# First recurrence by pairs of steps: bias written into PSUM by ScalarE, inputs turned by DMA three pairs ahead, one weight piece per eight steps

## The chip, the cores and the metric

One Trainium2 chip, one core of it. The metric is the device time of one execution in microseconds. The kernel before was run three times: 1013.06, 1014.47 and 1014.63 us, median 1014.47.

## The reference, cut to what matters

Two layers work on x of 64 sequences, 64 steps and 256 features. Each layer is a recurrence over the steps and then a feed-forward block, both with the residual added. The change is in the recurrence of the first layer, an LSTM with 256 hidden units:

```python
xW = jnp.einsum('ntd,dg->ntg', x, Wx) + b
def step(carry, xw_t):
    prev_h, prev_c = carry
    a = xw_t + prev_h @ Wh
    i = sigmoid(a[:, :H]); f = sigmoid(a[:, H:2*H]); o = sigmoid(a[:, 2*H:3*H]); g = tanh(a[:, 3*H:])
    next_c = f * prev_c + i * g
    next_h = o * jnp.tanh(next_c)
    return ((next_h, next_c), next_h)
x = x + ffn0(lstm(x, cond))       # ffn0: weights and activations fake-quantized, scales are global maxima
x = x + moe1(rnn(x, cond))        # a tanh recurrence, then top-2 routing over 8 experts and a shared one
```

The first feed-forward block needs the greatest absolute value of all hidden states before it can start, so the LSTM stands alone at the front of the kernel.

## The kernel before, in words

Everything is written as one program per engine, with semaphores between them; the order on each engine is written out by hand. Precision is kept by splitting each float32 operand into a high and a low float16 part, so that a product takes three matmuls: high by high, low weight by high, high weight by low. Values are held transposed, features on partitions: hidden state and inputs are 128 partitions by 2 halves (`k`) by 64 sequences.

**The LSTM** has 8 gate slots of 128 rows (two each for i, f, g, o, put in the order of `GATE_ORDER`). A step on TensorE has a state part (`h_part`, L525 to L540) and an input part (`x_part`, L509 to L523). Both have 8 slots by 2 halves by 3 products, 48 matmuls of 64 columns (one column a sequence), each with its own weight load. The state part does slots 0 to 5 first (24 matmuls on the high half of h, a wait for the low half, 12 more) and signals `ifg_done`; then the two slots of o. The input part of the next step is issued behind the state part of this one, into the other of two PSUM parities. It begins with two matmuls of a 16-row bias operand (L513, L514: 384 and 128 columns) that start the accumulation.

ScalarE then applies tanh to i, f and g together (L905, sigmoids by way of tanh), to o (L907), and to the new cell (L909). VectorE multiplies (L1202, 256 wide: both f by cell and i by g), adds them to the cell (L1205), makes the high half of h (L1210), h itself (L1212), its low half (L1216) and its maximum (L1217). The state part of the next step waits for the high half.

**The inputs** come two steps at a time: a tile of `xn` holds steps 2j and 2j+1 on 128 partitions. GpSimd copies a tile to a staging slot (L424), TensorE turns it with two float32 transposes into PSUM (L502), ScalarE takes the high half (L901) and VectorE the low half (L1176). A turn of the loop (`lstm_turn`) is four steps: two tiles.

**Weight pieces.** The feed-forward weights are quantized and transposed inside the loop, one of nine pieces per turn from turn 1 to 9: VectorE reduces, scales and takes reciprocals behind step 0 (L1228 to L1233), multiplies behind steps 1 and 2 (L1236, L1243), TensorE turns four blocks at the end of the turn (L559), ScalarE (L920) and VectorE (L1248) split the result. Before turn 1, VectorE waits for all three weight tensors (L1254).

**Loads** are all issued from SP's queue at the start without a wait: the condition, x in five chunks (tiles 0-1, 2-5, 6-11, 12-19, 20-31) around Wx and Wh, the three weight tensors of the block (L314 to L317), and the small tensors of the second layer. After the LSTM comes `greatest` (L1261) with its passage through TensorE, the quantization of h (L942) and the first feed-forward pass (L600).

## Time and profile before

| | |
|---|---|
| median of three runs | 1014.47 us |
| the profiled execution | 1012.93 us, span 1011.2 us |
| TensorE matmul busy | 893.1 us, 88% of the span, mean granted clock 0.958 |
| VectorE, ScalarE, GpSimd busy | 647.9, 472.4, 239.0 us |
| the chain that ended last | TensorE 73%, VectorE 8%, issue 7%, ScalarE 6% |
| of it, LSTM lines L523, L539 | 10% and 9% of the span |

The span is the time from the first to the last instruction on the core; the execution's own time is 1.7 us more. The chain of waits is followed back from the last instruction. The LSTM runs from the first matmul of the input part at 13.9 us to the last step's maximum at 245.3 us, 23% of the span; the profile shows nothing of another stage in that stretch but the work on weight pieces.

### The profile page before, as it was taken

Reading aid. Unit: us, or ns where it says so; the run is one execution under the profiler, and the core shown is the slowest. Engines: PE = TensorE matmul, PEld = TensorE weight load, DVE = VectorE, ACT = ScalarE, POOL = GpSimd, SP = SyncE. Lnnn points to the kernel's source line nnn. Section 1 sums busy time; section 2 is a strip of 40 time slices with the busy share of each in tenths; the row PEclk is TensorE's granted clock in tenths of the full one; section 3 lists DMA queues with packets and bytes.
Section 4 is the critical chain, followed back from the end, with each engine's and each line's share of the span. In section 5 each row is a group of like instructions: output and inputs, shape, how many; then the busy total and the mean of one; then the engine's idle time right before and its main releaser. Section 6 shows DMA issues by size and latency. Waiting matters only on the chain.

```text
span 1011.2 us, 33810 instructions
## 1 busy us (share of the span) xinstructions
PE 893.1 (88%) x12502; PEld 672.5 (67%) x12503; DVE 647.9 (64%) x1506; ACT 472.4 (47%) x805; POOL 239.0 (24%) x211
## 2 busy tenths in 40 slices
PE   4899999997998777799789889999994999999992
PEld 3899999996444333244578756666663888888881
DVE  5477776556643999799765466666674555565551
ACT  3233333334543999588555555555551333333330
POOL 1000000000000000000000014444436666656554
PEclk9899999998999899999799989999996999999996
DMA  9500000000000000000001323343434777777763
GB/s 232 143 0 0 0 0 2 1 0 2 0 0 1 1 0 0 0 1 0 1 2 42 101 62 109 117 109 130 131 98 111 139 105 107 101 100 103 98 85 42
DMA packets 87219, 57.51 MB, mean 57 GB/s; under 512 B 56049, under 2 KB 81028, under 8 KB 87174
## 3 DMA queue, kind: packets, MB, share of 16 engines
q1 hardware_dynamic: 71278, 33.61, 15.3%
q0 software_dynamic: 15856, 23.27, 12.4%
q8 instruction: 31, 0.51, 0.2%
q14 instruction: 14, 0.11, 0.0%
q10 hardware_dynamic: 40, 0.01, 0.0%
HBM read 19.19 MB, written 28.27 MB: 47 GB/s over the span
## 4 chain that ended last, share of the span: by engine, by line
PE 73%; DVE 8%; issue 7%; ACT 6%; DMA 2%; POOL 1%; DVEq 1%; SPq 0%; POOLq 0%; ACTq 0%
PE ps L600 11%; PE ps L839 10%; PE ps L523 10%; PE ps L856 9%; PE ps L539 9%; PE ps L626 5%; PE ps L684 4%; PE ps L778 4%; PE ps L742 3%; DVE maxes L1317 2%; PE ps L513 2%; DVE big L1337 2%; ACT big L968 1%; ACT tmp L965 1%; PE ps L676 1%
## 5 line engine op out<-in xcount | busy, mean ns | idle before, releaser
L474 POOL DMA_INDIRECT out<-tmp,wt_l x78 | 126.0, 1615 | 82.3 <-issue 52.6
L1106 ACT ACTIVATE tmp<-ps,b_t 128x256 f32<-128x256 f32 x156 | 65.5, 471 | 158.8 <-PE ps L839 158.8
L600 PE MATMUL ps<-xh,wt_h 128*128 (+1 forms) x288 | 112.0, 389 | 30.4 <-DVE maxes L1317 22.4
L839 PE MATMUL ps<-xl,big 128*128 128x256 f16 x936 | 111.2, 276 | 9.4 <-DMA xl<-rows 8.2
L600 PE MATMUL ps<-xh,wt_l 128*128 (+1 forms) x288 | 111.6, 387 | 0.0
L600 PE MATMUL ps<-xl,wt_h 128*128 (+1 forms) x288 | 111.2, 386 | 0.0
L1317 DVE TENSOR_REDUCE maxes<-big x72 | 87.7, 1220 | 35.5 <-ACT big L957 28.7
L856 PE MATMUL ps<-big,xl 128*128 x936 | 108.4, 273 | 0.0
L839 PEld LDWEIGHTS ps<-xl,big 128*128 x936 | 91.9, 99 | 23.9 <-issue 12.2
L523 PEld LDWEIGHTS ps<-big 128*128 128x128 f16 x3072 | 95.3, 99 | 17.8 <-issue 17.8
L523 PE MATMUL ps<-big 128*128 128x64 f16 x3072 | 103.2, 195 | 3.7 <-issue 3.7
L436 POOL DMA_INDIRECT rows<-wt_h,row_j x64 | 75.2, 1175 | 128.4 <-ACT wt_h L1057 75.2
L539 PE MATMUL ps<-big 128*128 128x64 f16 x3072 | 102.8, 194 | 1.1 <-issue 1.1
L539 PEld LDWEIGHTS ps<-big 128*128 128x128 f16 x3072 | 97.2, 99 | 2.4 <-issue 1.3
L856 PEld LDWEIGHTS ps<-big,xl 128*128 128x128 f16 x936 | 91.6, 98 | 10.6
L428 POOL MEMSET wt_l<- 128x532 f16 x1 | 0.5, 541 | 346.2 <-PE ps L626 346.2
L905 ACT ACTIVATE big<-ps 128x384 f32<-128x384 f32 x64 | 31.4, 491 | 101.1 <-PE ps L539 101.1
L600 PEld LDWEIGHTS ps<-xh,wt_h 128*128 128x128 f16 x288 | 28.6, 99 | 74.0 <-DVE maxes L1317 25.8
L1601 DVE CAST xl<-tmp 128x512 f16<-128x512 f32 x78 | 33.7, 432 | 66.7 <-ACT tmp L1106 66.4
L626 PE MATMUL ps<-wt_h,big 128*128 128x256 f16 x384 | 68.6, 281 | 8.4 <-DVE big L1378 8.4
L424 POOL COPY tmp<-xn 128x256 f32 x30 | 14.0, 467 | 197.7 <-PE ps L502 190.8
L1603 DVE TENSOR_TENSOR xl<-tmp,xl 128x512 f16<-128x512 f32 x78 | 54.0, 693 | 2.7
(240 smaller groups left out, 1730.6 us busy)
## 6 DMA issues: line engine op xcount, KB each, us to landing
tmp<-in_L_ffn_rw SPq DMA_DIRECT2D x16, 512.0 KB, 4.4
out<-xn SPq DMA_DIRECT2D x16, 256.0 KB, 5.3
rows<-wt_l POOLq DMA_DIRECT2D x1, 1862.0 KB, 9.2
xn<-in_x SPq DMA_DIRECT2D x2, 768.0 KB, 16.8
out<-tmp,wt_l POOLq DMA_INDIRECT x78, 3.9
big<-in_L_cond_Wx SPq DMA_DIRECT2D x1, 1024.0 KB, 5.7
big<-in_L_cond_Wh SPq DMA_DIRECT2D x1, 1024.0 KB, 8.0
xn<-in_x SPq DMA_DIRECT2D x2, 512.0 KB, 13.2
```

The costliest lines, as they stand in the source:

```text
L436: pool.indirect_dma_start(rows_dram[:, :], bass.IndirectOffsetOnAxis(index, 0), src, None, bounds_check=E * REGION - 1, oob_is_err=False). ...
L474: pool.indirect_dma_start(out[:, :], bass.IndirectOffsetOnAxis(dst_i[:, at:at + 1], 0), yr[u][:, h * D:(h + 1) * D], None, bounds_check=T ...
L523: pe.matmul(o, w[:, cols], v, start=False, stop=False, skip_group_check=True)
L539: mm = pe.matmul(o, w[:, cols], v, start=False, stop=low == 1, skip_group_check=True)
L600: mm = pe.matmul(o, w[:, piece, k * P:(k + 1) * P], r[x][:, k, :, :], start=n == 0, stop=n == 5)
L626: mm = pe.matmul(ps[:, j, h * D:(h + 1) * D], big16[:, ds(at, P)], w[:, pieces, cols], start=it == 0 and h == 0 and w is wt_h and x == 0, ...
L684: mm = pe.matmul(ps[:, 6, o * N:(o + 1) * N], w[:, cols], (lo if low else hi)(k), start=False, stop=last and low == 1, skip_group_check=True)
L839: mm = pe.matmul(ps[:, 2 * (u % 2) + ht // 2, (ht % 2) * UROWS:(ht % 2 + 1) * UROWS], big16[:, ds(e * EXP + low * 1024 + k * H1 + ht * P, P)],
L856: mm = pe.matmul(ps[:, 6 + u % 2, h * D:(h + 1) * D], h1r[u % 2][:, at:at + P], big16[:, ds(e * EXP + 2048 + wp * 1024 + ht * D, D)], star ...
L1106: ins = act.activation(hfr[u % 2][:, ht * UROWS:(ht + 1) * UROWS], ps[:, 2 * (u % 2) + b, (ht % 2) * UROWS:(ht % 2 + 1) * UROWS], ACT.Gelu ...
L1317: return dve.tensor_reduce(out_, in_, AX.X, ALU.max, apply_absolute_value=True)
L1603: dve.tensor_tensor(lo, hfr[u % 2][:, cols], hi, ALU.subtract).then_inc(u_lo, 1)
```

## The change

The LSTM is regrouped; nothing behind it is touched except that the maximum is taken over 32 columns and not 64.

- **Input part by pairs.** One input part now serves two steps: 48 matmuls of 128 columns in place of twice 48 of 64. Each slot holds its two steps side by side; three PSUM banks a parity (f; i and g; o) in place of two. Half of a pair's input part (slots 0 to 3) is issued behind the state part of the even step of the pair before, the other half behind that of the odd step.
- **Bias.** The bias matmuls run once at the start (128-wide selectors), ScalarE copies the result to `bias_rows` and from then on writes it into PSUM ahead of each pair: o behind even steps (256 columns), f and i, g behind odd ones (256 and 512 columns). The matmuls then only accumulate.
- **State part.** The order is f and most of i, g on the high half (20 matmuls), the wait for the low half, f low (4, then `f_done`), the rest of i, g (12, then `ig_done`), o (12). f comes first in `GATE_ORDER`. ScalarE takes f alone (128 columns), then i and g (256), then o; VectorE makes f by cell and i by g in two instructions of 128.
- **Inputs.** No GpSimd copy and no transposes on TensorE: ScalarE writes the high half and VectorE the low half from `xn` (float16, 128 by 256 each) three pairs ahead, and SP issues a DMA transpose (128 by 512 float16) into a ring of four.
- **Turns of eight steps**, one piece in each of turns 1 to 5 and two in each of turns 6 and 7, the last one's split behind the last step. The maximum of h is taken per pair, 256 wide.
- **SP's queue** now holds the 32 transposes in order between the loads, each behind a wait for its low half; the later x chunks and the block's weights are issued between the first ones, the small tensors of layer 1 behind the last.

The diff, cut to its core:

```diff
-GATE_ORDER = [0, 1, 2, 3, 6, 7, 4, 5]
+GATE_ORDER = [2, 3, 0, 1, 6, 7, 4, 5]
+XRING = 4
+AHEAD = XRING - 1
+STEPS = 2 * XRING
+LATE = PIECES // 2 - 4
+PIECE_AT = {1: ((0, 2, 4, 4, 5, 6),), 2: ((0, 1, 2, 3, 3, 4), (4, 5, 6, 7, 7, 8))}
...
+            def turn_x(j):
+                sp.wait_ge(x_low, j + 1)
+                if j >= XRING:
+                    sp.wait_ge(x_used, j - XRING + 1)
+                sp.dma_start_transpose(xt[:, j % XRING, :, :, :].rearrange("p h k c -> p (h k) c"),
+                                       xs[:, j % XRING, :, :].rearrange("p h d -> p (h d)")
+                                       ).then_inc(x_turned[j % XRING], 16)
+            load_x(1)
+            turn_x(0)
+            turn_x(1)
+            load_x(2)
+            turn_x(2)
+            turn_x(3)
+            load_x(3)
+            turn_x(4)
+            load_x(4)
+            sp.dma_start(wn[:, 0:IT, :], a["L0_ffn_w_gate"]...).then_inc(d_ffn[0], 16)
+            turn_x(5)
+            sp.dma_start(wn[:, IT:2 * IT, :], a["L0_ffn_w_up"]...).then_inc(d_ffn[1], 16)
+            turn_x(6)
             sp.dma_start(wn[:, 2 * IT:3 * IT, :]..., a["L0_ffn_w_down"]...).then_inc(d_ffn[2], 16)
+            for j in range(7, TILES):
+                turn_x(j)
...
+            def x_part(slot, par, half):
+                for s in range(4 * half, 4 * half + 4):
+                    g = GATE_ORDER[s]
+                    for k in range(KD):
+                        cols = slice(k * GATES + g * P, k * GATES + (g + 1) * P)
+                        for w, h in ((wx_h, 0), (wx_l, 0), (wx_h, 1)):
+                            mm = pe.matmul(gate_ps(par, s), w[:, cols], xt[:, slot, h, k, :], start=False, stop=False,
+                                           skip_group_check=True)
...
+                pe.wait_ge(h_hi, t + 1)
+                products(f, 0)
+                products(ig[:6], 0)
+                pe.wait_ge(h_lo, t + 1)
+                products(f, 1).then_inc(f_done, 1)
+                products(ig[6:], 0)
+                products(ig, 1).then_inc(ig_done, 1)
+                products(o, 0)
+                products(o, 1).then_inc(o_done, 1)
...
+            def lstm_turn(i, pieces, last=False):            # ScalarE
+                for r in range(STEPS):
+                    q = r // 2
+                    lstm_step(STEPS * i + r, r % 2, q % 2)
+                    if r % 2 == 0 and not (last and q == XRING - 1):
+                        preset((q + 1) % 2, 4, 6, 8, o_preset)
+                    if r % 2 == 1 and not (last and q >= XRING - 2):
+                        act.activation(ps[:, q % 2, 0:2 * P], bias_rows[:, 0:2 * P], ACT.Copy)
+                        preset(q % 2, 2, 2, 6, fig_preset)
+                    if r % 2 == 0 and not (last and q >= 1):
+                        x_up(XRING * i + q + AHEAD, (q + AHEAD) % XRING, i + (q + AHEAD) // XRING)
...
+            x_down(2, 2)                                     # VectorE
+            lstm_turn(0, ())
+            dve.wait_ge(d_ffn[0], 16)
+            dve.wait_ge(d_ffn[1], 16)
+            with dve.Fori(1, 1 + LATE) as i:
+                lstm_turn(i, (i - 1,))
+            dve.wait_ge(d_ffn[2], 16)
+            lstm_turn(6, (LATE, LATE + 1))
+            lstm_turn(7, (LATE + 2, LATE + 3), True)
```

In `PIECE_AT` the numbers of a piece are the steps of the turn behind which come: the reduction and scales, the first product, the second product, TensorE's transposes, ScalarE's copy, VectorE's low half.

## Rows read from the trace of the kernel before

**Rows 1.** Timeline of two steps: start, us, engine, line, operation, [idle before <-releaser]

```profile
191.44 1.56 PE L539 MATMUL ps<-big 128*128 128x64 f16 x48
...
192.69 0.49 ACT L905 ACTIVATE big<-ps 128x384 f32<-128x384 f32 x1 [1.86 <-PE ps L539]
...
193.21 0.42 DVE L1202 SCALAR_TENSOR_TENSOR cstate<-big 128x256 f32<-128x256 f32 x1 [1.24 <-ACT big L905]
...
193.67 0.29 DVE L1205 SCALAR_TENSOR_TENSOR big<-cstate 128x128 f32<-128x128 f32 x1
...
193.99 0.31 ACT L909 ACTIVATE big<-big 128x128 f32<-128x128 f32 x1 [0.65 <-DVE big L1205]
...
194.33 0.29 DVE L1210 SCALAR_TENSOR_TENSOR big<-big 128x128 f16<-128x128 f32 x1 [0.38 <-ACT big L909]
...
194.68 1.57 PE L539 MATMUL ps<-big 128*128 128x64 f16 x48
...
194.95 0.29 DVE L1216 TENSOR_TENSOR big<-big 128x128 f16<-128x128 f16 x1
...
196.19 0.33 PE L513 MATMUL ps<-tmp 16*128 16x384 f16 x1
...
196.51 1.57 PE L523 MATMUL ps<-big 128*128 128x64 f16 x48
...
197.92 0.41 PE L502 MATMUL ps<-ident,tmp 128*128 128x128 f32 x2
...
198.17 1.56 PE L539 MATMUL ps<-big 128*128 128x64 f16 x48
```

**Rows 2.** Groups by line, 0 to 300 us: count, busy us, mean ns, idle before

```profile
L907 ACT ACTIVATE big<-ps 128x128 f32<-128x128 f32 x64 | 17.4, 271 | 0.1
...
L901 ACT ACTIVATE big<-ps 128x256 f16<-128x256 f32 x32 | 11.7, 367 | 0.0
...
L1176 DVE TENSOR_TENSOR big<-ps,big 128x256 f16<-128x256 f32 x32 | 13.3, 415 | 0.0
...
L1248 DVE SCALAR_TENSOR_TENSOR wt_l<-ps,wt_h 128x512 f32 x9 | 6.2, 692 | 6.8 <-ACT wt_h L920 6.8
```

**Rows 3.** Timeline of a step with work on a weight piece

```profile
99.08 0.67 DVE L1228 TENSOR_REDUCE blk_s<-big 128x16 f32 x1
...
100.17 0.36 DVE L1202 SCALAR_TENSOR_TENSOR cstate<-big 128x256 f32<-128x256 f32 x1
...
108.07 0.63 PE L559 MATMUL ps<-ident,big 128*128 128x128 f32 x4
```

**Rows 4.** Timeline of the start: first input part, first state part, a weight load's issue

```profile
13.90 2.74 PE L523 MATMUL ps<-big 128*128 128x64 f16 x48
...
16.91 2.41 PE L539 MATMUL ps<-big 128*128 128x64 f16 x48
...
16.19 4.11 SPq L314 DMA_DIRECT2D big<-in_L_ffn_w_gate  x1
```

**Rows 5.** TensorE after its first stall; window: engines busy, clock, DMA share, GB/s

```profile
26.62 1.81 PE L523 MATMUL ps<-big 128*128 128x64 f16 x31 [3.12 <-issue]
...
26.00:28.00 2.00, 1.38 (x27) 1.38 (x27) 0.00 (x0) 0.00 (x0) 0.00 (x0) 0.50 1.12 207
```

**Rows 6.** Timeline in the routing stage: two matmuls of 128 columns a row

```profile
644.55 0.28 PE L768 MATMUL ps<-ident,xh 128*128 128x128 f16 x2
...
644.66 0.28 PE L768 MATMUL ps<-ident,xl 128*128 128x128 f16 x2
```

**Rows 7.** Timeline of the last stage: first crossbar transpose and its first reader

```profile
777.26 1.42 SPq L363 DMA_TRANSPOSE xl<-rows  x1
...
781.73 8.01 PE L839 MATMUL ps<-xl,big 128*128 128x256 f16 x48 [8.22 <-DMA xl<-rows]
```

**Rows 8.** Timeline: state part of the last step

```profile
241.67 1.57 PE L539 MATMUL ps<-big 128*128 128x64 f16 x48
```

**Rows 9.** Window in the second recurrence, columns as in rows 5

```profile
600.00:620.00 20.00, 18.78 (x263) 12.95 (x261) 13.44 (x44) 9.72 (x18) 9.47 (x8) 1.00 0.38 108
```

More of the change, by code:

```diff
@@ L402, in _ @@
             n += 1
-            pool.wait_ge(d_x[0], 32)
-            for slot in range(2):
-                pool.tensor_copy(xs[:, slot, :], xn[:, slot, :]).then_inc(x_staged, 1)
             step(pool.memset(before[:, :, :], 1.0))
@@ L497, in _, with gate_ps @@
             mm.then_inc(cond_t, 1)
-            def x_transpose(j, slot):
-                pe.wait_ge(x_staged, j + 1)
-                for k in range(KD):
-                    mm = pe.transpose(ps[:, 4 + slot, k * P:(k + 1) * P], xs[:, slot, k * P:(k + 1) * P], ident[:, :])
-                mm.then_inc(x_tr, 1)
-            def gate_ps(u, s):
-                return ps[:, u, s * N:(s + 1) * N] if s < 6 else ps[:, 2 + u, (s - 6) * N:(s - 5) * N]
-            def x_part(u, slot, wait):
-                if wait is not None:
-                    pe.wait_ge(xt_lo, wait)
-                pe.matmul(ps[:, u, 0:6 * N], brow0, sel0[:, 0:6 * N], start=True, stop=False, skip_group_check=True)
-                pe.matmul(ps[:, 2 + u, 0:2 * N], brow0, sel0[:, 6 * N:8 * N], start=True, stop=False,
-                          skip_group_check=True)
-                for s, g in enumerate(GATE_ORDER):
-                    o = gate_ps(u, s)
+            def gate_ps(par, s):
+                bank, at = (0, s) if s < 2 else (2, s - 2) if s < 6 else (4, s - 6)
+                return ps[:, bank + par, at * P:(at + 1) * P]
@@ L562, in _, with h_part, products @@
-            x_transpose(0, 0)
+                        for w, h in ((wx_h, 0), (wx_l, 0), (wx_h, 1)):
+                            mm = pe.matmul(gate_ps(par, s), w[:, cols], xt[:, slot, h, k, :], start=False, stop=False,
+                                           skip_group_check=True)
+                if half:
+                    mm.then_inc(x_used, 1)
+            def h_part(t, u, par):
+                def products(pairs, low):
+                    for s, k in pairs:
+                        g = GATE_ORDER[s]
+                        cols = slice(k * GATES + g * P, k * GATES + (g + 1) * P)
+                        for w in ((wh_h,) if low else (wh_h, wh_l)):
+                            mm = pe.matmul(gate_ps(par, s)[:, u * N:(u + 1) * N], w[:, cols], hb[:, u, low, k * N:(k + 1) * N],
+                                           start=False, stop=low == 1, skip_group_check=True)
+                    return mm
+                f, ig, o = ([(s, k) for s in slots for k in range(KD)] for slots in (range(2), range(2, 6), range(6, 8)))
+                pe.wait_ge(h_hi, t + 1)
+                products(f, 0)
[6 more added lines that the diff above has]
+                products(o, 1).then_inc(o_done, 1)
@@ new lines, in lstm_turn @@
+            def lstm_turn(i, pieces, last):
+                for r in range(STEPS):
+                    q, u = r // 2, r % 2
+                    h_part(STEPS * i + r, u, q % 2)
+                    if not (last and q == XRING - 1):
+                        n = (q + 1) % XRING
+                        if u == 0:
+                            pe.wait_ge(x_turned[n], 16 * i + 16 * (1 + (q + 1) // XRING))
+                        pe.wait_ge(o_preset if u else fig_preset, XRING * i + q + 1)
+                        x_part(n, n % 2, u)
+                    for n, w in enumerate(pieces):
+                        if r != PIECE_AT[len(pieces)][n][3]:
+                            continue
+                        pe.wait_ge(wq_step, 5 * w + 5)
+                        for c in range(4):
+                            mm = pe.transpose(ps[:, 6, c * P:(c + 1) * P], wd[:, c * P:(c + 1) * P], ident[:, :])
+                        mm.then_inc(w_tr, 1)
@@ new lines, in preset @@
+            def preset(par, bank, s0, s1, done):
+                act.activation(ps[:, bank + par, 0:(s1 - s0) * P], bias_rows[:, s0 * P:s1 * P], ACT.Copy).then_inc(done, 1)
+            def lstm_turn(i, pieces, last=False):
+                for r in range(STEPS):
+                    q = r // 2
[7 more added lines that the diff above has]
+                        x_up(XRING * i + q + AHEAD, (q + AHEAD) % XRING, i + (q + AHEAD) // XRING)
+                    for n, w in enumerate(pieces):
+                        if r != PIECE_AT[len(pieces)][n][4]:
+                            continue
+                        act.wait_ge(w_tr, w + 1)
+                        act.activation(wt_h[:, ds(2 * w, 2), :], ps[:, 6, :].rearrange("p (q c) -> p q c", q=2), ACT.Copy,
+                                       scale=WS).then_inc(wt_hi_done, 1)
@@ L923, in _ @@
+            act.wait_ge(d_x[0], 32)
+            x_up(0, 0, 0)
+            x_up(1, 1, 0)
             act.wait_ge(d_wx, 16)
```

261 lines of the change are left out of this document (116 added, 145 removed).

## The prediction

> **What bounds the kernel now.** The page's slices come first: TensorE is at nine tenths or more through the whole LSTM, so the question is whether its work or the loop through the other engines sets the pace. The groups by line say what an instruction costs, not this; the timeline of two steps does [rows 1]. Follow first the loop of data. State part at 191.44, tanh of i, f, g at 192.69 (1.25 later: 36 of 48 matmuls, then the last one's own length), products at 193.21, cell at 193.67, its tanh at 193.99, the high half of h at 194.33, next state part at 194.68: 1.25 + 0.52 + 0.46 + 0.32 + 0.34 + 0.35 = 3.24 us. Then TensorE's own work: state part 194.68 to 196.19 (1.51), bias matmuls to 196.51 (0.32), input part to 197.92 (1.41), two float32 transposes to 198.17 (0.25, every other step). That is 3.24 and 3.49, a pair 6.73. Each piece of work begins where the one before it ends: TensorE has no gap, and the data loop is just as long. Both have to be cut for a gain, and the smaller cut counts.
>
> The change does cut both. What was 6.73 a pair must be worked out anew as the longer of two loops.
>
> **TensorE's loop after.** 48 matmuls of 64 columns start 0.0293 apart (1.41 / 48), so the state part is 1.41; the extra 0.1 of the 1.51 and the 0.32 are the change from 128-row to 16-row operands and back, and go with the bias matmuls. Half an input part is 24 matmuls of 128 columns. The nearest rows have two such matmuls, each with its own weight load, 0.11 apart [rows 2]: 0.0555 each, 1.33 a step. Transposes: none. In all 1.41 + 1.33 = 2.74 against 3.37 before.
>
> The Trainium skill ("TensorE: Matmul & The Clock Gate", section Back-to-back issue gap) speaks against this: in a stream of weight loads and matmuls it gives about 81 ns a matmul of 128 columns; by that estimate the half would be 1.94, the step 3.35. The trace does not agree: its rows at 55.5 ns have the same pairing [rows 2].
>
> **The data loop after.** i and g are again complete behind the 36th matmul: 1.25. The tanh is 256 wide; ScalarE took 0.367 for 256 from PSUM [rows 3] and 0.49 for 384 [rows 1]: 0.38, and 0.03 to VectorE as before. The product of i and g is 128 wide, 0.29 as the cell's is, and 0.04: 0.33 for 0.46. The rest stays: 0.32 + 0.34 + 0.35. Sum 3.00. The wait for the low half now comes behind 20 matmuls (0.59), before behind 24. Its subtraction starts 0.27 behind the state part's start and ends at 0.56 [rows 1], 0.06 more to TensorE: 0.62, so 0.03 is lost: **3.03 a step**, TensorE idle for 0.26 of it. f's tanh (0.271 [rows 3]) starts at about 0.93 and ends at 1.20, its product by 1.52, ahead of i and g at 1.69. Bounds: 2.95 if the strided reads cost nothing and the wait is met, 3.24 if f's tanh and product hold up the ones behind them as much as they shorten them. I take 3.03, for every term has a row.
>
> What hides the rest: ScalarE's bias copies and high halves (0.37 for 256; for 512 I estimate 0.6, from 0.37 for 256 and 0.49 for 384) fall between the cell's tanh at 2.35 and f's of the next step at 3.96, in odd steps 0.9 of work, in even 0.6. VectorE's odd steps carry the pair's maximum and the low half of an input, 0.415 each for 256 [rows 3], starting about 0.33 apart behind the low half of h: done at 1.2, when f's tanh is. That cover is thin, nothing more fits there.
>
> 63 steps: 31.5 pairs by (6.73 - 6.06) = **-21.2 us**.
>
> **Weight pieces.** Before, a piece costs TensorE its four transposes, 0.45 (0.63 less the tail of a lone matmul [rows 4]); VectorE's 0.67 reduction and the two small ones push the product from behind its tanh by 1.09 from the reduction's start [rows 4], which the next transposes hid. Nine times 0.45 = 4.05. After, VectorE is in the loop. The reduction behind an even step ends the chain at 1.57, f's product 1.90: 0.2 late. The transposes pass TensorE's slack by 0.19. A turn with one piece: 0.4, five times 2.0. Turns with two put a product of 0.69 (as long as L1248, of the same size [rows 3]) behind an odd step (0.4 late, twice), and the low half of one piece ahead of the reduction of the next (0.83 late): 2.2, and 1.7 in turn 7, which has less input work. 5.9 in all: **+1.9**.
>
> **The start.** The first input part began at 13.90 and the first state part at 16.91 [rows 5]. Now the first input must go through ScalarE, VectorE and a DMA transpose that SP issues behind the second x chunk, that is behind 0.25 + 2 + 0.5 MB, at a queue rate of 207 GB/s [rows 6] some 13 to 14 us, and 1 to 2 of its own: 16.0. Then the whole pair's part, 48 matmuls of 128 columns at the low clock first: 48 of 64 took 2.74 there [rows 5], that is 0.057 each, 128 columns 0.11; mostly cold, 4.6 us. First state part at 20.6: **+3.7** (bounds +1.5 and +7).
>
> From 16.91 to 241.67, the last step's state part [rows 5, 7], are 224.8; 212.0 are 31.5 pairs and 4.05 the pieces, so 8.7 were lost in the first steps: a stall of 3.12 without a releaser while the queues were full, and the clock at 0.50 behind it [rows 6]. This goes in part, since the loads are now spread out. A new one comes: before step 8 VectorE waits for the second weight tensor, which SP issues only behind the transpose of tile 5 and behind 2.25 MB of x and weights that follow tile 4. Issued from about 35 us on, 3 MB at 207 GB/s end at 49.5; step 8's first product is due at 20.6 + 24.2 + 1.2 = 46. So 3.5 us of wait, some 2.5 at the low clock after it (TensorE fell to half after a gap of 3.1), 1.5 of stalls of the old kind: 7.5 for 8.7, **-1.2** (bounds -6.7 and +6). One weight tensor alone occupies SP for 4.11 [rows 5]; a transpose behind it waits that long too, and tile 5 is the one near its due time.
>
> **The tail.** VectorE's low half of the last piece, 0.69 [rows 3], now stands between the last maximum and `greatest`: **+0.6**. The second layer's small loads move behind the 32nd transpose (behind step 58, about 200 us); they are wanted only after the last step, 241.67 before [rows 7]: nothing. GpSimd's copies were idle cover anyway: nothing.
>
> **The transposes in steady state.** A tile's low half is written at 1.2 in the even step after its pair; its input part begins two steps later at 1.4, so 6.3 us for SP's wait, issue and transfer. The only crossbar transposes here are of twice the size and from DRAM: issued at 777.26, read at 781.73 [rows 8], at most 4.5. From SBUF none is shown. From both sides: 2.5 (half the bytes) to 9 (twice as slow); I take under 6.3, hence nothing.
>
> **The sum.** -21.2 + 1.9 + 3.7 - 1.2 + 0.6 = -16.2. The profiled execution had 1012.93 us (span 1011.2 and 1.7 around it): 996.7. It lies 1.5 under the median of the runs, so the median should be **998**.
>
> **Rivals.**
> *The start is smooth.* Loads spread out mean no long stall and no fall of the clock: 5 to 7 less, 992. For it: full queues stood behind the old stall. Against: the wait for the second weight tensor. 0.10.
> *The data loop is not shortened* (3.24). Two tanhs and two products in a row cost what the narrow ones save; TensorE's relief is worth only the transposes: 0.13 by 63 = 8.2 of 21.2. 1010. Against it: f's pair has 0.17 to spare. 0.10.
> *The transposes come late.* Place: the input part behind the even step. Each pair then lasts as long as low half to landing, less 0.2. It decides from 6.3 us on; the gain is spent at a pair 0.51 longer, 6.8 us. At 9 us: 8.8 a pair, 86 us more, 1084; at 7.2, 1013 + 14 = 1027. For it: small descriptors from SBUF and one queue in order; against: [rows 8]. 0.10.
> *Matmuls of 128 columns don't keep pace with their weight loads.* From 0.066 each ((3.03 - 1.44) / 24) TensorE is the bound, from 0.077 the gain is spent; at half as slow again as the rows, 0.083, a step is 3.43, 25 us more: 1023. Against: [rows 2]. 0.03. The Trainium skill's rule above is of this kind; by its 81 ns the estimate would be 1020.
> *The clock falls with the new idle share* (0.26 of 3.03). TensorE busy 18.78 of 20 us in the other recurrence kept it at 1.00 [rows 9], so with 9% idle I give it 0.02; at half clock a step would be over 5 us.
>
> **How the numbers follow.** The forecast has 0.65: 0.60 for the sum within its start's bounds (990 to 1006), 0.05 for a start so slow that it ends near the old time. A measurement here tells 0.2%, 2 us, from no change. Faster: 0.60 + 0.10 + most of the second rival 0.10 + 0.01 = 0.81; same 0.05; slower 0.14. The range leaves out the late transposes, the slow matmuls and the clock: from the smooth start with a quicker loop (985) to the unshortened loop with a slow start (1012).
>
> **What would show it.** Right: state parts 3.0 apart, 6.06 a pair; x matmuls 0.0555 apart; tanh of i and g about 0.38; TensorE idle before state parts, released by VectorE; first state part near 20.6. Wrong: idle before input parts released by a DMA (late transposes), input parts of 1.9, f's product ending after the tanh of i and g, many waits of ScalarE for a transpose's slot, or TensorE's releaser at step 8 more than 5 us late.

## The result, and the profile after

The changed kernel takes 1006.35 us, the median of five runs (1003.4 to 1008.02), beside 1013.96 us (1011.8 to 1014.63) for the kernel before on the same chip. The ratio is 0.9927, with a 95% interval from 0.9906 to 0.9949: faster by 7.6 us. The forecast was 998 us, 16 less than before. The profiled execution had 1003.4 us.

One remark on names. The prediction counts the groups of rows in the order in which it comes to them, and the headings run otherwise: what it calls rows 2, 3, 4, 5, 6, 7 and 8 stands under Rows 6, 2, 3, 4, 5, 8 and 7. From here on the numbers are those of the headings.

The page of the changed kernel (its span is 1001.7 us), the line of the chain by engine; then TensorE's two groups of the LSTM (busy, mean ns | idle before them and what ended most of it):

```profile
PE 59%; DVE 17%; ACT 9%; issue 8%; DMA 3%; POOL 1%; DVEq 1%; SPq 1%; ACTq 0%; POOLq 0%
...
L547 PE MATMUL ps<-big 128*128 128x64 f16 x3072 | 102.6, 194 | 19.4 <-DVE big L1266 16.7
...
L535 PE MATMUL ps<-tmp,big 128*128 128x128 f16 x1536 | 98.6, 222 | 0.0
```

The chain by engine gave TensorE 73% before and gives it 59% now, VectorE 17% for 8%. The loop of data, through all three engines, has taken the place of TensorE's work. L547 is the state part, and it now waits for VectorE's high half of h (L1266); L535 is the input part, which waits for nothing.

A step in the steady loop, from the timeline of the changed kernel (start, us, engine, line, operation, [idle before <- releaser]):

```profile
113.36 0.28 DVE L1268 SCALAR_TENSOR_TENSOR big<-big 128x128 f32 x1
...
113.50 1.61 PE L547 MATMUL ps<-big 128*128 128x64 f16 x48 [0.17 <-DVE big L1266]
113.77 0.29 DVE L1272 TENSOR_TENSOR big<-big 128x128 f16<-128x128 f16 x1
...
114.79 0.38 ACT L929 ACTIVATE big<-ps 128x256 f32<-128x256 f32 x1
...
114.94 1.50 PE L535 MATMUL ps<-tmp,big 128*128 128x128 f16 x24
...
115.28 0.29 DVE L1258 SCALAR_TENSOR_TENSOR cstate<-big 128x128 f32<-128x128 f32 x1 [0.23 <-ACT big L929]
115.60 0.29 DVE L1261 SCALAR_TENSOR_TENSOR big<-cstate 128x128 f32<-128x128 f32 x1
115.93 0.31 ACT L935 ACTIVATE big<-big 128x128 f32<-128x128 f32 x1 [0.51 <-DVE big L1261]
...
116.27 0.29 DVE L1266 SCALAR_TENSOR_TENSOR big<-big 128x128 f16<-128x128 f32 x1 [0.38 <-ACT big L935]
...
116.62 1.61 PE L547 MATMUL ps<-big 128*128 128x64 f16 x48 [0.17 <-DVE big L1266]
```

Read it as [rows 1] were read. From the state part at 113.50 to the tanh of i and g at 114.79 are 1.29, to the product of i and g at 115.28 0.49, to the sum 0.32, to its tanh 0.33, to the high half 0.34, to the next state part 0.35: 3.12. TensorE has worked for 2.94 of these and then idles 0.17 until VectorE releases it. Before, a pair took 6.73 and a step 3.24 or 3.49. The input part of 24 matmuls takes 1.50; without the last one's own 0.22 that is 23 starts in 1.28, or 0.0556 each, as [rows 6] had it.

Behind the fifth step of a turn with a weight piece:

```profile
119.39 0.29 DVE L1266 SCALAR_TENSOR_TENSOR big<-big 128x128 f16<-128x128 f32 x1 [0.38 <-ACT big L935]
...
120.22 0.68 DVE L1301 TENSOR_TENSOR big<-big,blk_s 128x512 f32<-128x512 int16 x1
...
120.96 0.66 PE L578 MATMUL ps<-ident,big 128*128 128x128 f32 x4 [1.39 <-DVE big L1301]
...
121.45 1.56 PE L547 MATMUL ps<-big 128*128 128x64 f16 x48
```

The high half of h is made at 119.39, so the state part could have begun at 119.74. Ahead of it in TensorE's order stand the four transposes of the piece (L578), and these wait until VectorE has made the second product (L1301), at 120.90. The state part begins at 121.45. The waits between the start and 245 us have a row for it, five times in turns 1 to 5 (us in total, times, longest):

```profile
PE ps L578 <- DVE big L1301: 7.0, 5, 1.4
```

The start, the stall in the eighth step, and the wait for the second weight tensor; then three windows (engines busy with counts, TensorE's clock, share and rate of the DMA):

```profile
14.41 4.28 PE L535 MATMUL ps<-tmp,big 128*128 128x128 f16 x48
...
18.53 1.56 PE L547 MATMUL ps<-big 128*128 128x64 f16 x48
```

```profile
40.14 1.46 PE L547 MATMUL ps<-big 128*128 128x64 f16 x44 [0.17 <-DVE big L1266]
...
44.37 0.29 PE L547 MATMUL ps<-big 128*128 128x64 f16 x4 [2.78 <-issue]
...
51.59 0.29 DVE L1254 SCALAR_TENSOR_TENSOR cstate<-big 128x128 f32<-128x128 f32 x1 [4.91 <-DMA big<-in_L_ffn_w_up]
```

```profile
42.00:44.00 2.00, 0.00 (x0) 0.00 (x0) 0.47 (x2) 0.00 (x0) 0.00 (x0) 1.00 1.09 200
46.00:48.00 2.00, 2.00 (x32) 2.00 (x31) 0.69 (x3) 0.00 (x0) 0.00 (x0) 0.50 1.15 214
80.00:230.00 150.00, 134.99 (x3272) 127.54 (x3269) 108.60 (x360) 89.09 (x275) 0.00 (x0) 1.00 0.12 24
```

TensorE stops after 44 of 48 matmuls for 2.78 us with no releaser ("issue"), at a DMA share of 1.09; the granted clock is 0.50 behind it (1.2 GHz, the lower of its two levels), and then VectorE waits 4.91 us for `w_up`. Between one high half of h and the next, these two steps take 5.41 and 7.71 us where 3.09 is the rule: 2.3 and 4.6 are lost. In the long stretch the clock stays at 1.00 although TensorE is busy for 135.0 of 150 us only.

The transposes (L326: duration of the issue, then the time to landing, min/median/max), and the end of the LSTM:

```profile
L326 SPq DMA_TRANSPOSE tmp<-tmp x32: 1189/1191/2293, 6.8 to 218.0; - x32
...
DMA to landing us min/median/max: 2.4/2.5/9.3
```

```profile
233.16 1.57 PE L547 MATMUL ps<-big 128*128 128x64 f16 x48 [1.51 <-DVE big L1266]
...
237.56 0.18 DVE L1323 TENSOR_REDUCE colmax<-maxes 128x1 f32<-128x32 f32 x1
```

### The profile page after: what moved, and what is told of

Its sections match the earlier page's. It is cut to its first block, busy times and chain, and to the rows that moved or that the text cites. A ratio compares the mean times of both kernels' runs of the same rounds, so it can differ in the third digit from the quotient of the medians.

```text
span 1001.7 us, 30420 instructions
## 1 busy us (share of the span) xinstructions
PE 861.4 (86%) x10780; PEld 649.3 (65%) x10781; DVE 656.3 (66%) x1538; ACT 522.7 (52%) x963; POOL 224.0 (22%) x179
## 4 chain that ended last, share of the span: by engine, by line
PE 59%; DVE 17%; ACT 9%; issue 8%; DMA 3%; POOL 1%; DVEq 1%; SPq 1%; ACTq 0%; POOLq 0%
PE ps L621 11%; PE ps L860 11%; PE ps L877 10%; PE ps L547 6%; PE ps L647 5%; PE ps L705 4%; PE ps L799 4%; PE ps L763 3%; DVE maxes L1377 2%; ACT big L935 2%; DVE cstate L1258 2%; DVE big L1261 2%; ACT big L929 2%; DVE big L1397 2%; DVE big L1266 2%
## 5 line engine op out<-in xcount | busy, mean ns | idle before, releaser
L547 PE MATMUL ps<-big 128*128 128x64 f16 x3072 | 102.6, 194 | 19.4 <-DVE big L1266 16.7
L547 PEld LDWEIGHTS ps<-big 128*128 128x128 f16 x3072 | 95.8, 98 | 28.8 <-DVE big L1266 25.9
L535 PE MATMUL ps<-tmp,big 128*128 128x128 f16 x1536 | 98.6, 222 | 0.0
L535 PEld LDWEIGHTS ps<-tmp,big 128*128 128x128 f16 x1536 | 89.1, 99 | 0.6 <-DMA tmp<-tmp 0.6
L647 PE MATMUL ps<-wt_l,big 128*128 128x256 f16 x192 | 53.8, 280 | 0.0
L799 PE MATMUL ps<-big 128*128 128x256 f16 x384 | 48.3, 278 | 5.6 <-DVE big L1508 5.6
```

The lines of the kernel that those rows point to most:

```text
L535: mm = pe.matmul(gate_ps(par, s), w[:, cols], xt[:, slot, h, k, :], start=False, stop=False, skip_group_check=True)
L547: mm = pe.matmul(gate_ps(par, s)[:, u * N:(u + 1) * N], w[:, cols], hb[:, u, low, k * N:(k + 1) * N], start=False, stop=low == 1, skip_gro ...
L647: mm = pe.matmul(ps[:, j, h * D:(h + 1) * D], big16[:, ds(at, P)], w[:, pieces, cols], start=it == 0 and h == 0 and w is wt_h and x == 0, ...
L799: pe.matmul(ps[:, 4 + tt // 2, (tt % 2) * D:(tt % 2 + 1) * D], h1(hp, ht)[:, tt * P:(tt + 1) * P], big16[:, at:at + D], start=n == 0 and t ...
```

## The experiments

Each ratio is to the kernel before on the same chip. e0 to e3 ran together, then e4 to e7, e8 and e9, e10 alone, e11 and e12. e6, e7, e9 and e10 were run once; the five runs of the changed kernel lie between 1003.4 and 1008.0, so what those four show is read from their steps more than from their time. The length of a step is taken between two high halves of h.

### e0_after_again: the changed kernel once more

No edit.

> The changed kernel once more, as the measure for the three others on the same chip: 1003 to 1008 us, steps of 3.12 and, once in each of turns 1 to 5, of 4.91.

1006.26 us, ratio 0.9933 (0.9919 to 0.9947). This is the base for what follows.

### e1_piece5: the piece's transposes one step later

```diff
-PIECE_AT = {1: ((0, 2, 4, 4, 5, 6),), ...
+PIECE_AT = {1: ((0, 2, 4, 5, 5, 6),), ...
```

> The changed kernel, with TensorE's transposes of a single piece put behind step 5 and not step 4 of the turn (PIECE_AT for one piece: 0, 2, 4, 5, 5, 6). Theory: in turns 1 to 5 TensorE waits behind step 4 for the second product, which VectorE makes only behind the low half of that same step; a step of 4.91 instead of 3.12 comes of it, five times. Then those five steps fall to 3.1 to 3.3 and the kernel gets 8 to 9 us faster than the changed one (about 997 to 998). Rival, the transposes themselves and not the wait cost the time: the same 1.8 us appear behind step 5, and the time stays at 1006.

998.76 us, ratio 0.9866 (0.9849 to 0.9884), 7.5 less than the base. Timeline of the same stretch:

```profile
118.79 0.68 DVE L1301 TENSOR_TENSOR big<-big,blk_s 128x512 f32<-128x512 int16 x1
...
121.10 0.61 PE L578 MATMUL ps<-ident,big 128*128 128x128 f32 x4
```

The second product now ends at 119.47, 1.6 ahead of the transposes at 121.10, and these follow the input part without a wait. The step of 4.91 has become 3.24, in each of turns 2 to 5. In turn 1, 5.17 became 3.50; another step there takes 4.30, with TensorE still slow behind the first turn (24 matmuls in 2.75 us for 1.50), and e0 has steps of 3.97 and 4.14 at that place. It was the wait, not the transposes.

### e2_load_late: VectorE waits for the second weight tensor ahead of turn 4

```diff
             dve.wait_ge(d_ffn[0], 16)
+            with dve.Fori(1, 4) as i:
+                lstm_turn(i, (i - 1,))
             dve.wait_ge(d_ffn[1], 16)
-            with dve.Fori(1, 1 + LATE) as i:
+            with dve.Fori(4, 1 + LATE) as i:
```

> The changed kernel, but VectorE waits for the second weight tensor ahead of turn 4, where its first piece is due, and not ahead of turn 1. Theory: the 4.9 us of VectorE before step 8 are this wait; with it the interval before step 8 falls from 7.7 to between 3.1 and 4.6 and the kernel gets 3 to 4 us faster. Rival, full queues hold something else as long (the input of that pair, or instructions): less than 1 us.

1003.43 us, ratio 0.991 (0.9895 to 0.9924), 2.8 less, a little under the 3 to 4 expected. TensorE's stop in the eighth step:

```profile
46.60 0.29 PE L547 MATMUL ps<-big 128*128 128x64 f16 x4 [3.87 <-issue]
```

VectorE's wait is gone: from the eighth high half to the next are 4.94 us, in the changed kernel 7.71. TensorE's stop is still there, so it does not come of that wait; the profile names nothing behind it. It is 3.87 long here and 2.78 in the changed kernel's profile, but 1.71 in that of e0, which is the same kernel: its length differs from run to run. What stays the same is its place, behind the 44th matmul of this step, in the changed kernel and in e0 to e5, e7, e9 and e10.

### e3_fc_wait: a wait moved from the product to the sum

```diff
-                dve.wait_ge(fc_done, t + 1)
                 dve.wait_ge(ig_tanh, t + 1)
...
+                dve.wait_ge(fc_done, t + 1)
                 dve.wait_ge(ig_prod, t + 1)
```

> The changed kernel, with VectorE's wait for its own product of f and cell moved from ahead of the product of i and g to ahead of the sum of both. Theory: the product of i and g starts 0.10 behind the end of its tanh where 0.03 was taken, because two waits stand ahead of it; then its start falls to 0.41 behind the tanh's start, a step to 3.05, and the kernel gets 4 us faster (63 by 0.07). Rival, the 0.07 belong to the tanh of two gates from PSUM: nothing changes, within 1 us.

1005.05 us, ratio 0.9923 (0.9909 to 0.9937), and steps of 3.12 as in the base. By the time it was a miss. The timeline says more (L1257 is the product, L1261 the sum):

```profile
115.46 0.38 ACT L929 ACTIVATE big<-ps 128x256 f32<-128x256 f32 x1
...
115.88 0.29 DVE L1257 SCALAR_TENSOR_TENSOR cstate<-big 128x128 f32<-128x128 f32 x1 [0.16 <-ACT big L929]
116.27 0.29 DVE L1261 SCALAR_TENSOR_TENSOR big<-cstate 128x128 f32<-128x128 f32 x1
```

The product comes 0.42 behind its tanh, no longer 0.49, and the sum 0.39 behind the product, no longer 0.32. The 0.07 went where the wait went. I first read only the length of the step here, and so went on to look for another cause, in e7, e9 and e10.

### e4_both: e1 and e2 together

> The changed kernel with both edits: transposes of a single piece behind step 5, and VectorE's wait for the second weight tensor ahead of turn 4. If the two losses are separate they add: 7.5 and 2.8 measured alone, so about 996 us and 10 us faster than the changed kernel. Rival, they overlap (what one gives back the other waits for): 998 to 999.

996.36 us, ratio 0.9829 (0.9802 to 0.9855): 9.9 less than the base by the medians, from two chips, and 10.5 by the ratios, where 7.5 and 2.8 add up to 10.3. Within the spread of the runs the two losses add.

### e5_both_hlo: e4 without one wait ahead of the low half of h

```diff
                 dve.wait_ge(hs_done, t + 1)
-                dve.wait_ge(h_hi, t + 2)
                 dve.tensor_tensor(hb[:, 1 - u, 1, :], h, hi, ALU.subtract).then_inc(h_lo, 1)
```

> The same with both edits, and VectorE's subtraction for the low half of h waits for h alone and no longer also for the high half, which the same engine made before it. Theory: inside the loops this subtraction starts 0.41 behind h and not 0.33 as in the unrolled turns, because of a second wait on a register's value; the state part then takes 1.61 and not 1.57, a step 3.12 and not 3.09. Then steps inside the loops fall to 3.09, 40 of them, 1.2 us in all. Rival: the wait costs nothing, steps stay at 3.12.

994.53 us, ratio 0.9807 (0.9788 to 0.9826). In the timeline the low half (L1271) now follows L1268 by 0.32 in the loops too, where it was 0.41:

```profile
114.36 0.28 DVE L1268 SCALAR_TENSOR_TENSOR big<-big 128x128 f32 x1
...
114.50 1.57 PE L547 MATMUL ps<-big 128*128 128x64 f16 x48 [0.17 <-DVE big L1266]
114.68 0.29 DVE L1271 TENSOR_TENSOR big<-big 128x128 f16<-128x128 f16 x1
...
115.76 0.38 ACT L929 ACTIVATE big<-ps 128x256 f32<-128x256 f32 x1
```

From the state part to the tanh of i and g are 1.26 for 1.29, and the loop's steps are 3.09 as the unrolled ones. For 40 steps that is 1.2 us, of the 1.8 between the medians, whose intervals overlap.

### e6_ahead2: inputs two pairs ahead in place of three

```diff
-AHEAD = XRING - 1
+AHEAD = XRING - 2
```

> The changed kernel with the inputs split and turned two pairs ahead and not three. It measures the transpose: the low half is then written at 1.2 in the same step in which the input part is due at 1.4, so that a pair lasts from low half to landing (L) plus 5.6. Theory, L at most 4.5: a pair of 8 to 10 us in place of 6.24, the kernel 60 to 120 us slower, and three pairs ahead leave 2 us of slack. Rival, L near 6.3 (three ahead is just enough): a pair of 11.5 to 12, some 180 us slower. Rival, L under 1: about no change.

1086.23 us, TensorE's mean clock 0.930. One of the late transposes:

```profile
123.19 0.42 DVE L1226 TENSOR_TENSOR tmp<-xn,tmp 128x256 f16<-128x256 f16 x1
...
123.63 1.19 SPq L326 DMA_TRANSPOSE tmp<-tmp  x1
...
126.14 2.47 PE L535 MATMUL ps<-tmp,big 128*128 128x128 f16 x24 [2.15 <-DMA tmp<-tmp]
```

From the start of VectorE's low half at 123.19 are 0.44 to SP's issue and 2.95 to the input part that was waiting, 2.5 of it from the issue. Without the wait the input part would have come 0.8 behind the low half's start (126.14 less the 2.15 of waiting is 123.99). Three pairs ahead it is due a pair of 6.24 later, at 7.0, so some 4 us are in hand. The rival of late transposes is real at one pair less, where it costs 80 us: a pair takes 9.4 on the average, of the 8 to 10 expected. Not all of it is waiting. The 24 matmuls above take 2.47 for 1.50, and the granted clock is 0.85 in the mean from 150 to 230 us, so that part of the 80 is the lower clock behind the gaps.

### e7_merged: one product of 256 columns again

The cell is moved beside g in memory for it, and ScalarE writes around it; the products and waits become:

```diff
                 dve.wait_ge(f_tanh, t + 1)
-                dve.scalar_tensor_tensor(out=igfc[:, SC:2 * SC], in0=gc[:, 0:SC], scalar=1.0, in1=cell,
-                                         op0=ALU.add, op1=ALU.mult).then_inc(fc_done, 1)
-                dve.wait_ge(fc_done, t + 1)
                 dve.wait_ge(ig_tanh, t + 1)
-                dve.scalar_tensor_tensor(out=igfc[:, 0:SC], in0=gc[:, SC:2 * SC], scalar=1.0, in1=gc[:, 2 * SC:3 * SC],
-                                         op0=ALU.add, op1=ALU.mult).then_inc(ig_prod, 1)
+                dve.scalar_tensor_tensor(out=igfc, in0=gc[:, 0:2 * SC], scalar=1.0, in1=gc[:, 2 * SC:4 * SC],
+                                         op0=ALU.add, op1=ALU.mult).then_inc(ig_prod, 1)
```

> The changed kernel with one product of 256 on VectorE (f by cell and i by g together, the cell moved beside g) in place of two of 128; ScalarE's tanhs stay apart. Theory: the product after the tanh of i and g then takes 0.42 and not 0.29, a step 3.20 to 3.25, the kernel 6 to 8 us slower than the changed one. Rival, the gap of 0.10 ahead of the product comes of there being two of them, and goes: a step of 3.15, 2 us slower.

1013.95 us, all of the gain gone; steps of 3.22 to 3.26. The product is L1257, the sum L1260:

```profile
109.72 0.38 ACT L929 ACTIVATE big<-ps 128x256 f32<-128x256 f32 x1
...
110.21 0.43 DVE L1257 SCALAR_TENSOR_TENSOR cstate<-big 128x256 f32<-128x256 f32 x1 [0.56 <-ACT big L929]
110.67 0.29 DVE L1260 SCALAR_TENSOR_TENSOR big<-cstate 128x128 f32<-128x128 f32 x1
```

The sum comes 0.46 behind the product in place of 0.32 to 0.33: the split is worth 0.13 a step, which is 8.2 us in 63. The product still comes 0.49 behind the tanh. It too has two waits ahead of it.

### e8_queue: the last chunk of x behind the eighth transpose, on top of e5

```diff
             turn_x(4)
-            load_x(4)
             sp.dma_start(wn[:, 0:IT, :], a["L0_ffn_w_gate"]...
...
+            turn_x(7)
+            load_x(4)
-            for j in range(7, TILES):
+            for j in range(8, TILES):
                 turn_x(j)
...
-            for c in range(3, len(X_CHUNKS) - 1):
-                act.wait_ge(d_x[c], 32)
-            with act.Fori(1, 1 + LATE) as i:
+            act.wait_ge(d_x[3], 32)
+            with act.Fori(1, 4) as i:
+                lstm_turn(i, (i - 1,))
+            act.wait_ge(d_x[4], 32)
+            with act.Fori(4, 1 + LATE) as i:
```

> The kernel with both edits and the shorter wait for h, and the last x chunk (1.5 MB, first used in turn 4) issued behind the transpose of tile 7 and not ahead of the first weight tensor; ScalarE waits for it ahead of turn 4. Theory: TensorE's stall without a releaser in step 7 (2.8 to 4.1 us, always behind the 44th matmul of the state part, with the granted clock at 0.50 behind it) comes of DMA queues filled by these loads, which hold up its instructions. Then the stall and the slow clock go and the kernel gets 3 to 5 us faster than 994.5. Rival, the stall belongs to the place in the program whatever the queues hold: it stays, and the time with it, within 1 us.

990.85 us, ratio 0.9787 (0.9771 to 0.9804). That is 3.7 less than e5 by the medians, from two chips, and 2.0 by the ratios, whose intervals overlap; in the traces the stretch from the first high half of h to the last is 198.8 for 203.7. A window of e5, the same one in e8 (columns as above), and then from e8 the stretch in which the moved chunk is loaded, and a new stop behind it:

```profile
42.00:44.00 2.00, 0.00 (x0) 0.00 (x0) 0.47 (x2) 0.00 (x0) 0.00 (x0) 1.00 1.12 230
```

```profile
42.00:44.00 2.00, 1.84 (x42) 1.66 (x37) 1.21 (x5) 1.42 (x6) 0.00 (x0) 1.00 0.68 205
```

```profile
54.00:62.00 8.00, 7.59 (x194) 7.25 (x191) 5.83 (x19) 4.83 (x16) 0.00 (x0) 1.00 1.22 214
...
64.10:65.30 1.20, 0.00 (x0) 0.00 (x0) 0.70 (x3) 0.25 (x1) 0.00 (x0) 1.00 0.09 19
```

```profile
65.37 0.36 PE L548 MATMUL ps<-big 128*128 128x64 f16 x7 [1.29 <-issue]
```

In e5 TensorE stands still from 42 to 44 at a DMA share above 1, and is at a granted clock of 0.50 from 46 to 48. With 1.5 MB moved away it goes on, at full clock; the first eight steps take 24.9 us for 30.8. The stop is gone from e11 and e12 too, which have the same order of loads. So it is not tied to its place alone: it needs these loads. But a high DMA share alone doesn't make it. While the moved chunk is loaded, at a share of 1.22 from 54 to 62, TensorE is busy for 7.6 of 8 us; a new stop of 1.29 comes only 2 us behind, at a share of 0.09, and makes two steps of 4.02 and 3.38 where 3.09 was. e11 has such a stop at the same place (1.41, to 65.39), e12 one of 1.29 within the load (to 60.62) and one of 0.75 behind it (to 66.42). What TensorE lacks in these stops the profile doesn't say, and no run here does. The expectation's guess, its instructions, would fit a stop that comes behind the same matmul in ten traces; nothing shows it.

### e9_contig: contiguous reads from PSUM

```diff
-                act.activation(gc[:, SC:3 * SC].rearrange(...), of_step(2, par, u, 4 * P), ACT.Tanh,
+                act.activation(gc[:, SC:3 * SC], ps[:, 2 + par, 0:2 * P], ACT.Tanh,
```

ScalarE's tanh of i and g takes 256 columns in one run, half of which are the other step's; the selection of the step's own is left out.

> The changed kernel, but ScalarE's tanh for i and g reads the first 256 columns of its bank in one run, not four runs of 64: it leaves out the choice of the step's own columns, so that half of the gates are those of the neighbour step. Theory: the 0.07 by which the product starts later behind this tanh than taken (0.48 for 0.41) are the price of the four strided runs; then the product starts 0.41 behind it and steps fall to 3.05. Rival, the tanh behind another tanh costs it: steps stay at 3.12.

1006.43 us, steps of 3.12, the product 0.48 to 0.49 behind its tanh. Strided runs cost nothing here.

### e10_igfirst: i and g ahead of f on ScalarE and VectorE

```diff
-                act.wait_ge(f_done, t + 1)
-                act.activation(gc[:, 0:SC]..., of_step(0, par, u, 2 * P), ACT.Tanh, ...).then_inc(f_tanh, 1)
                 act.wait_ge(ig_done, t + 1)
                 act.activation(gc[:, SC:3 * SC]..., of_step(2, par, u, 4 * P), ACT.Tanh, ...).then_inc(ig_tanh, 1)
+                act.wait_ge(f_done, t + 1)
+                act.activation(gc[:, 0:SC]..., of_step(0, par, u, 2 * P), ACT.Tanh, ...).then_inc(f_tanh, 1)
...
+                dve.wait_ge(ig_tanh, t + 1)
+                dve.scalar_tensor_tensor(out=igfc[:, 0:SC], in0=gc[:, SC:2 * SC], ...).then_inc(ig_prod, 1)
                 dve.wait_ge(f_tanh, t + 1)
                 dve.scalar_tensor_tensor(out=igfc[:, SC:2 * SC], in0=gc[:, 0:SC], ...).then_inc(fc_done, 1)
                 dve.wait_ge(fc_done, t + 1)
-                dve.wait_ge(ig_tanh, t + 1)
-                dve.scalar_tensor_tensor(out=igfc[:, 0:SC], in0=gc[:, SC:2 * SC], ...).then_inc(ig_prod, 1)
                 dve.wait_ge(ig_prod, t + 1)
```

> The changed kernel, with ScalarE's tanh of i and g ahead of that of f, and VectorE's products in the same order; TensorE's order is unchanged. It shows what the product of i and g waits for when no tanh stands ahead of theirs. Theory, what costs the 0.07 is the tanh of f right ahead of it on ScalarE: the product then starts 0.41 behind the tanh's start. Rival, the 0.07 belong to this tanh wherever it stands: 0.48. In either case f comes last and the step gets longer: tanh of f from 1.54 to 1.82, its product from 1.85, the sum from 2.18 in place of 2.07, so steps of 3.2 and a kernel 6 to 8 us slower.

1011.75 us, steps of 3.22 to 3.26: f first is worth 0.13 to 0.14 a step. The product of i and g is L1254 here:

```profile
114.44 0.38 ACT L926 ACTIVATE big<-ps 128x256 f32<-128x256 f32 x1 [0.88 <-PE ps L547]
...
114.86 0.29 DVE L1254 SCALAR_TENSOR_TENSOR cstate<-big 128x128 f32<-128x128 f32 x1 [0.49 <-ACT big L926]
...
115.07 0.29 DVE L1257 SCALAR_TENSOR_TENSOR cstate<-big 128x128 f32<-128x128 f32 x1
115.39 0.29 DVE L1261 SCALAR_TENSOR_TENSOR big<-cstate 128x128 f32<-128x128 f32 x1
```

0.42 behind its tanh. I took that for the price of the tanh of f right ahead on ScalarE. But the product has also lost its second wait here; the run changes both at once and can't tell them apart. The sum has two waits, the pending one (fc_done, of the product just ahead) listed first, and comes after 0.32: no loss.

### e11_swap and e12_nofc: the order of the two waits, and one of them gone

Both on top of e8. e11:

```diff
-                dve.wait_ge(fc_done, t + 1)
                 dve.wait_ge(ig_tanh, t + 1)
+                dve.wait_ge(fc_done, t + 1)
```

> e8_queue with the two waits ahead of the product of i and g in the other order: first the tanh of i and g, which comes last, then fc_done, which was met before it. Theory (formed from e3_fc_wait, where the product came to 0.42 and the sum went to 0.40 when fc_done was moved, and from e7_merged, where two waits stood ahead of the product and its 0.49 stayed): an instruction of VectorE with two waits begins 0.07 late when the last one listed is the one still pending, as if the met one were taken up again behind it; where the pending one is listed first, as ahead of the high half of h (0.34 from the cell's tanh), it costs nothing. Then the product starts 0.42 behind its tanh, the sum stays at 0.32, a step is 3.02, and 63 steps save 4.4 us: 986.5. Rival, the reading of e10_igfirst (a tanh right behind another one hands over 0.07 later): the product stays at 0.48 and the time at 991. A second rival: any second wait costs 0.07, in whatever order: also 0.48 and 991, and then e12_nofc alone is faster.

e12 leaves out the wait for fc_done; the sum still comes behind both products, through the wait for the later one.

```diff
-                dve.wait_ge(fc_done, t + 1)
                 dve.wait_ge(ig_tanh, t + 1)
```

> e8_queue without the wait for fc_done ahead of the product of i and g; nothing takes its place, for the sum waits for the product behind it on the same engine. Theory (the second wait costs 0.07 a step, whichever order decides it): product 0.42 behind its tanh, sum 0.32, step 3.02, 4.4 us less than e8_queue: 986.5. Rival (the tanh of f right ahead on ScalarE): 0.48, 991. If this one is faster and e11_swap is not, every second wait costs; if both are, it is the order.

e11: 990.41 us, ratio 0.9752 (0.9726 to 0.9779). e12: 987.73 us, ratio 0.9732 (0.9707 to 0.9756). Timeline of e12 (L1260 is the product, L1263 the sum):

```profile
114.87 0.38 ACT L930 ACTIVATE big<-ps 128x256 f32<-128x256 f32 x1
...
115.28 0.29 DVE L1260 SCALAR_TENSOR_TENSOR cstate<-big 128x128 f32<-128x128 f32 x1 [0.16 <-ACT big L930]
115.61 0.29 DVE L1263 SCALAR_TENSOR_TENSOR big<-cstate 128x128 f32<-128x128 f32 x1
```

The product follows its tanh by 0.41 to 0.42 in both, with the tanh of f where it always was, and a step is 3.02 in both. The tanh of f on ScalarE is not the cause; it is the second wait, where the one still pending is listed last. Of the time, e12 shows it: its interval lies below that of e8. Between the medians, from two chips, are 3.1 us, between the ratios 5.5, for the 4.4 expected; in the traces the stretch from the first high half of h to the last is 195.3 for 198.8, and a turn of eight steps 24.33 for 24.80, which is 0.06 a step. e11 does not show it: its ratio is lower than e8's, with overlapping intervals. Its turns are 24.47, for two steps in each of them are 3.16 to 3.18, in e12 one. The step that e11 has more is the one with the reduction of a piece. Its two products in e11:

```profile
74.46 0.23 DVE L1257 SCALAR_TENSOR_TENSOR cstate<-big 128x128 f32<-128x128 f32 x1
...
74.79 0.29 DVE L1261 SCALAR_TENSOR_TENSOR cstate<-big 128x128 f32<-128x128 f32 x1
```

The reduction pushes f's product to 74.46, and it ends at 74.69, behind the tanh of i and g (74.62). So here fc_done is the wait still pending, and the swap has put it last: the second product comes 0.33 behind the start of the first. In the same step of e8, with fc_done listed first, it is 0.27, and in e12, without the wait, 0.20. The same rule holds, with the parts of the two waits exchanged; these 0.13 are what a turn of e11 takes more than one of e12 (24.47 for 24.33).

e12 is the best version of all: 26 us, 2.7%, under the kernel before.

## Why the prediction was right or wrong

It was right on the sign and on what becomes the bound, and forecast a gain twice too large. Two of its steps failed: the price of a weight piece in a turn with one, and the 0.03 between the tanh of i and g and their product. In the order of its steps:

**TensorE's loop**: right. Matmuls of 128 columns start 0.0556 apart, each with a weight load. The Trainium skill ("TensorE: Matmul & The Clock Gate", section Back-to-back issue gap) gives about 81 ns for such a stream; the trace does not agree: the 1536 of them take 98.6 us, 0.064 each, with those at the lower clock and the tail of each group counted in. Nor did the clock fall with the idle share: it is 1.00 from 80 to 230 us.

**The data loop**: forecast 3.03, measured 3.09 in the unrolled turns and 3.12 in the loops. The term that failed is the second one, "and 0.03 to VectorE as before": the product came 0.11 behind the end of its tanh, not 0.03, since it has two waits where the one of before had one, with the one still pending listed last (e3, e11, e12). The loss of 0.03 for the low half was forecast for every step. The unrolled turns have it not (1.26 there), the loops have 0.03, and e5 takes it away with one wait. 23 steps by 3.09 and 40 by 3.12 are 195.9, forecast 190.9: **5.0 us** of the miss.

**Weight pieces**: this step failed. "The transposes pass TensorE's slack by 0.19. A turn with one piece: 0.4" counts what the transposes take and not what they wait for; that wait was put at nothing without a reason. The second product and the transposes stand behind the same step, and TensorE reaches them, after its input part, before VectorE has even begun the product; before the change the product was made behind step 2 of the turn and the transposes stood at its end. Measured: 1.86 a turn (26.82 for 8 by 3.12), 2.1 in turn 1, 9.6 in the five. e1 took back 7.5 us with one digit. The reduction, priced at 0.2 a turn, cost 0.05 (3.17 for 3.12). Turns with two pieces were forecast at 2.2 and 1.7 and are 1.35 and 0.9; their transposes do come a step behind the second product or with slack. All pieces: 11.8 for 5.9, **5.9 us** of the miss.

**The start**: the first state part is at 18.53, forecast 20.6 (+1.6 for +3.7). Transposes were there sooner, and TensorE began the pair's input part at 14.41 and not at 16.0; it took 4.12 to the state part where 4.6 were forecast. **2.1 in favour.**

**The first turn**: 31.65 for 24.7 between the first high half and the ninth, so 6.9 lost, forecast 7.5. Causes as forecast, a stall without a releaser, the lower clock, and the wait for the second weight tensor (4.91 for 3.5). That the sum comes near is in part luck, for the stall of one and the same kernel was 2.78 in one run and 1.71 in another (e0). e2 and e8 show that it was avoidable: 24.9 in e8. The rival of a smooth start did not come, but was one edit away. **0.6 in favour.**

**The tail**: from the last state part to `greatest` 4.40 (237.56 less 233.16), before 3.96 (245.63 less 241.67): +0.44 for +0.6.

**The transposes**: right. 2.5 us from issue to landing, the lower bound given, and 2.95 from the start of the low half (e6), where 7.0 are to be had.

In sum 5.0 + 5.9 - 2.1 - 0.6 = 8.2; measured, the last state part is at 233.16 where the forecast had 241.67 - 16.8 = 224.87, 8.3 later. Less the 0.2 of the tail, and less 1.4 by which everything behind the LSTM was shorter (764.1 for 765.6 us, no more than the runs of one kernel differ), the profiled execution is 6.7 over the forecast 996.7. The two failed steps alone make 10.9; that the miss is smaller is due to errors the other way, at the start above all. The steps gained 16.1 us (212.0 less 195.9) where 21.2 were forecast, and the pieces gave back 7.8 (11.8 for 4.05) where 1.9 were.

Of the rivals, the one that the data loop is not shortened comes nearest in time (1010), but not in its cause: steps are 3.09 to 3.12 and not 3.24, and e7 shows that the narrow product is worth 0.13.

## What to carry over

When work is moved in an order written by hand, look for each instruction not only at what it takes but at who makes its operand and behind which step that one now stands: two instructions that meet behind the same step cost the whole loop, and one step's distance between them costs next to nothing. On the path that sets the end, a wait that another one already implies is worth taking out: it cost 0.07 a step here. A large load issued into a stretch with tight timing can be spread or moved while the data are not needed for long: 1.5 MB moved took a stall and the lower clock behind it away, and left a smaller stall.

## What the runs showed of the hardware that I had not expected

- VectorE starts an instruction 0.11 behind the release of its wait, and not 0.03 to 0.04, when a wait that is already met is listed ahead of it (L1258; e3, e7, e9). With the pending one first (e11; the sum of e10) it does not. Where the reduction of a piece made the other wait the pending one, e11 paid and e8 did not. One case does not fit: in a loop a met wait behind the pending one cost the low half 0.41 for 0.32 (e5), in unrolled turns nothing, while e11's product has a met wait behind the pending one in the same loop at no cost. The wait taken out in e5 asks for another value (t + 2) than the rest (t + 1); whether that is the reason no run shows.
- A DMA transpose of 128 by 512 float16 in SBUF occupies SP for 1.19 us and lands after 2.5; the one issued at 38.21, at a DMA share of 1.04, took 9.3.
- TensorE stopped for 2.8 us, in e0 1.7 and in e2 3.9, with no releaser, at a DMA share above 1, each time behind the same matmul; with a load of 1.5 MB moved, this stop was gone (e8, e11, e12) and smaller ones of 0.8 to 1.4 came within that load or behind it, in e8 at a share of 0.09. The cause is open.
- TensorE's granted clock stayed at 1.00 for 150 us in which it was busy for 135.0, with gaps of 0.17 us in most steps and of 1.4 once in some turns.
